# Map stage of a convolution and FFN block: centres of Y1 copied in four blocks and added from PSUM, H16 in two buffers, new orders of the engines' work

### What is the reference?

```python
y = _layernorm(tok2, norm2_w, norm2_b)
y = _gelu(y @ fc1_w + fc1_b)                       # 192 channels
ymap = y.transpose(0, 2, 1).reshape(b, mlp, h, w)
dw = conv_general_dilated(ymap, dw_w, padding=((2, 2), (2, 2)), feature_group_count=mlp)   # 5x5, depthwise
dw = _gelu(dw + dw_b[None, :, None, None])
y = y + dw.reshape(b, mlp, h * w).transpose(0, 2, 1)
tok2 = y @ fc2_w + fc2_b + tok2
...
x = x + conv_block(_ln_c(x))
t = _ln_t(tokens of x)
h = relu(q_acc(q_acc(q_mul(t) @ q_mul(W1).T) + q_mul(b1)))     # fp8 operands, fp16 results, 384 hidden
x = x + q_acc(q_acc(q_mul(h) @ q_mul(W2).T) + q_mul(b2))
```

### Which lines change?

Y1 is laid out in four blocks of 13 windows. SyncE copies the centres of a block as soon as ScalarE has evacuated the block's windows, instead of all of them after the last window. The Gelu of the convolution writes its PSUM bank in place, and VectorE's addition reads that bank and YS and writes Z2; `conv` therefore waits for the addition instead of the Gelu before it takes a bank again. H16 has two buffers. The windows from the twelfth on go through five PSUM banks instead of three. The order of the pieces is another one on TensorE, ScalarE, VectorE, and of one piece on GpSimd and SyncE; STD, RES, RB and VS share buffers. The edits for shared buffers and the last pieces of the orders are cut here.

```diff
-YG, YC = 3, 32
+WBANK = [4 + r % 3 for r in range(12)] + [(0, 1, 4, 5, 6)[(r - 12) % 5] for r in range(12, NG)]
+WFREE = [max([q + 1 for q in range(r) if WBANK[q] == WBANK[r]], default=0) for r in range(NG)]
+WLAST = max(r + 1 for r in range(NG) if WBANK[r] < 3)
+YB = 4
+BW = NWIN // YB
+BR_END = tuple(((b + 1) * BW + 1) // 2 for b in range(YB))
...
-        Y1 = sb("Y1", [128, MLP, NWIN])
-        YS = sb("YS", [128, YG, YC, NWIN])
+        Y1 = sb("Y1", [128, YB, MLP, BW])
+        YS = sb("YS", [128, YB, C, BW])
...
-        H16 = sb("H16", [128, 3, FT], fp16)
+        H16 = sb("H16", [128, 2, 3, FT], fp16)
...
+        def pair_of(r):
+
+            b, i = divmod(2 * r, BW)
+            if i + 1 < BW:
+                return Y1[0:KW, b, :, i:i + 2]
+            step = (MLP - 1) * BW + 1
+            o = b * MLP * BW + i
+            return y1f[0:KW, o:o + 2 * step].rearrange("p (w s) -> p s w", w=2)[:, ::BW, :]
...
-            def centres(u):
-
-                hold(sp, sp_passed, act_win, times(sp, u, NG) + NG if isinstance(u, int) else sp.snap(u * NG + NG))
-                for g in range(YG):
+            def centres(v):
+
+                for b in range(YB):
+                    hold(sp, sp_passed, act_win, v * NG + BR_END[b] if isinstance(v, int) else sp.snap(v * NG + BR_END[b]))
+                    if b == 0 and not isinstance(v, int):
+                        hold(sp, sp_passed, dve_ys, sp.snap(v * NCG))
+                    if b == 0 and isinstance(v, int) and v > 0:
+                        hold(sp, sp_passed, dve_ys, v * NCG)
                     for half in range(2):
                         for ox in range(WX):
                             p0 = (ox + 2) * RI + 2
-                            sp.dma_start(YS[64 * half + ox * RO:64 * half + (ox + 1) * RO, g, :, :],
-                                         Y1[p0:p0 + RO, half * C + g * YC:half * C + (g + 1) * YC, :]).then_inc(ys_loaded[g], 16)
+                            sp.dma_start(YS[64 * half + ox * RO:64 * half + (ox + 1) * RO, b, :, :],
+                                         Y1[p0:p0 + RO, b, half * C:(half + 1) * C, :]).then_inc(ys_loaded, 16)
...
-                centres(u)
...
+                if follow:
+                    centres(u + 1 if isinstance(u, int) else sp.snap(u + 1))
...
-                if follow:
-                    begin(u + 1 if isinstance(u, int) else pool.snap(u + 1))
...
+                if follow:
+                    begin(u + 1 if isinstance(u, int) else pool.snap(u + 1))
...
-                M.matmul(P[0:C, B_VAR2, CV:2 * CV], REP[:, :], VS[0][:, :], start=True, stop=True).then_inc(pe_rep, 1)
+                if not isinstance(v, int) or v > 1:
+                    pe.wait_ge(act_h, v * NF - NF if isinstance(v, int) else pe.snap(v * NF - NF))
+                M.matmul(P[0:C, B_REP2, 0:CV], REP[:, :], VS[:, :], start=True, stop=True).then_inc(pe_rep, 1)
...
-                    pe.wait_ge(act_conv, n12 + (q + 1 - NB_CV))
+                    pe.wait_ge(dve_ys, n12 + (q + 1 - NB_CV))
...
-                                     WC[:, (half * C + c) * MW:(half * C + c + 1) * MW], Y1[0:KW + 1, half * C + c, :], start=True, stop=True)
+                                     WC[:, (half * C + c) * MW:(half * C + c + 1) * MW], Y1[0:KW + 1, :, half * C + c, :], start=True, stop=True)
...
-                    if r >= 3:
-                        pe.wait_ge(act_win, n26 + (r - 2))
+                    if WFREE[r]:
+                        pe.wait_ge(act_win, n26 + WFREE[r])
...
+                beside(var2, v7, 0)
+                ffn(hidden, 1)
+                beside(var2, v7, 1)
                 conv(n12, 0)
-                beside(var2, v7, 0)
+                ffn(output, 0)
+                ffn(hidden, 2)
                 conv(n12, 1)
-                beside(var2, v7, 1)
+                ffn(output, 1)
+                beside(var2, v7, 2)
+                ffn(hidden, 3)
                 conv(n12, 2)
-                ffn(hidden, 1)
-                beside(var2, v7, 2)
+                beside(var2, v7, 3)
+                beside(var2, v7, 4)
+                ffn(output, 2)
+                beside(var2, v7, 5)
+                ffn(hidden, 4)
+                ffn(output, 3)
                 conv(n12, 3)
-                ffn(output, 0)
-                beside(var2, v7, 3)
                 conv(n12, 4)
-                ffn(hidden, 2)
-                beside(var2, v7, 4)
                 conv(n12, 5)
-                ffn(output, 1)
-                beside(var2, v7, 5)
+                beside(var2, v7, 6)
                 conv(n12, 6)
-                beside(var2, v7, 6)
-                ffn(hidden, 3)
                 conv(n12, 7)
-                ffn(output, 2)
                 conv(n12, 8)
-                beside(gather2, v)
-                ffn(hidden, 4)
+                ffn(output, 4)
                 conv(n12, 9)
-                ffn(output, 3)
                 conv(n12, 10)
                 conv(n12, 11)
-                ffn(output, 4)
-
-                if prev:
-                    hold(pe, pe_passed, act_y, o5 + NF)
-                turn(None, n7, n12, 0)
-                turn(v if follow else None, n7, n12, 1)
-                for j in range(NX):
-                    fc2(n7, j)
-                    if j + 2 < NX:
-                        turn(None, n7, n12, j + 2)
-                    beside(spread2, v, v7, j)
-
-                beside(windows, v, v26, 0, 1, 2)
+                beside(gather2, v)
+                pe.wait_ge(act_y, o5 + NF)
+                turn(n7, n12, 0)
+                turn(n7, n12, 1)
+                turn(n7, n12, 2)
+                fc2(n7, 0)
+                beside(spread2, v, v7, 0)
+                beside(spread2, v, v7, 1)
+                fc2(n7, 1)
+                turn(n7, n12, 3)
+                fc2(n7, 2)
+                beside(spread2, v, v7, 2)
+                beside(spread2, v, v7, 3)
+                turn(n7, n12, 4)
+                fc2(n7, 3)
+                turn(n7, n12, 5)
+                beside(spread2, v, v7, 4)
+                fc2(n7, 4)
+                beside(spread2, v, v7, 5)
+                turn(n7, n12, 6)
+                beside(spread2, v, v7, 6)
+                fc2(n7, 5)
+                fc2(n7, 6)
+                beside(windows, v, v26, 0)
+                beside(windows, v, v26, 1)
                 mean3(third, n5, n7, 0)
+                beside(windows, v, v26, 2)
                 mean3(third, n5, n7, 1)
                 beside(windows, v, v26, 3)
+                var3(n5, 0)
                 mean3(third, n5, n7, 2)
-                var3(n5, 0)
                 beside(windows, v, v26, 4)
+                beside(windows, v, v26, 5)
+                beside(windows, v, v26, 6)
+                beside(windows, v, v26, 7)
                 mean3(third, n5, n7, 3)
+                beside(windows, v, v26, 8)
                 var3(n5, 1)
-                beside(windows, v, v26, 5)
+                var3(n5, 2)
                 mean3(third, n5, n7, 4)
-                var3(n5, 2)
-                beside(windows, v, v26, 6)
+                beside(windows, v, v26, 9)
+                beside(windows, v, v26, 10)
                 var3(n5, 3)
-                beside(windows, v, v26, 7)
                 var3(n5, 4)
-                beside(windows, v, v26, 8)
+                beside(windows, v, v26, 11)
+                beside(windows, v, v26, 12)
                 gather3(u)
-                beside(windows, v, v26, *range(9, 18))
+                beside(windows, v, v26, 13)
+                beside(windows, v, v26, 14)
+                beside(windows, v, v26, 15)
+                beside(windows, v, v26, 16)
+                beside(windows, v, v26, 17)
+                beside(windows, v, v26, 18)
+                beside(windows, v, v26, 19)
                 spread3(u, n5, 0)
+                beside(windows, v, v26, 20)
...
-                if j >= 1:
-                    act.wait_ge(dve_h8, n5 + j)
-                A.activation(H16[:, :, :], P[:, B_H:B_H + 3, :], ACT.Copy).then_inc(act_h, 1)
+                if j >= 2:
+                    act.wait_ge(dve_h8, n5 + (j - 1))
+                A.activation(H16[:, j % 2, :, :], P[:, B_H:B_H + 3, :], ACT.Copy).then_inc(act_h, 1)
...
-                    A.activation(Z2[:, :, GP * q:GP * (q + 1)],
-                                 P[:, B_CV + q % NB_CV, 0:GP * NWIN].rearrange("p (c w) -> p w c", w=NWIN), ACT.Gelu).then_inc(act_conv, 1)
+                    p = P[:, B_CV + q % NB_CV, 0:GP * NWIN]
+                    A.activation(p, p, ACT.Gelu).then_inc(act_conv, 1)
...
+                beside(square2, v, v7, 2)
+                ffn(hidden16, 1)
+                beside(square2, v, v7, 3)
+                ffn(out16, 0)
+                ffn(hidden16, 2)
                 convolved(n12, 0)
-                beside(square2, v, v7, 2)
+                ffn(out16, 1)
+                beside(square2, v, v7, 4)
+                ffn(hidden16, 3)
```

(196 more changed lines are left out.)

39 lines of the change are left out of this document (21 added, 18 removed).

### What did one profiled run look like?

One profiled execution on the slowest core, in us unless ns is written; L12 is line 12 of the kernel. 1 busy time (PEld: TensorE's weight loads), 2 busy tenths in 40 slices (PEclk: granted clock), 3 DMA queues, 4 the chain that ended last, 5 costly groups with the idle time before them and its releaser, 6 DMA issues.

```text
span 8307.5 us, 206789 instructions
## 1 busy us (share of the span) xinstructions
PE 7205.1 (87%) x75964; PEld 4439.2 (53%) x75964; DVE 5258.8 (63%) x7973; ACT 4763.8 (57%) x7962; POOL 2585.4 (31%) x2024
## 2 busy tenths in 40 slices
PE   8969999999999999997788888888888888888887
PEld 3335545555445454553665656565565656565654
DVE  6867777777777777776555555555545555555554
ACT  6646655656556565664455656565655555555654
POOL 0013433433433433433123232323232232323232
PEclk9989999999999999998799999999999999999997
DMA  7744444434434444443233333333333333333331
GB/s 210 229 108 100 103 93 97 103 93 104 96 93 104 96 94 102 98 96 87 53 66 64 68 66 66 70 61 68 61 68 62 67 66 64 65 67 64 68 68 38
DMA packets 434304, 715.57 MB, mean 86 GB/s; under 512 B 111226, under 2 KB 353740, under 8 KB 408864
## 3 DMA queue, kind: packets, MB, share of 16 engines
q1 hardware_dynamic: 433809, 708.88, 37.1%
HBM read 395.33 MB, written 166.64 MB: 68 GB/s over the span
## 4 chain that ended last, share of the span: by engine, by line
PE 30%; DVE 9%; issue 7%; ACT 4%; SPq 1%; DVEq 0%; ACTq 0%; DMA 0%; POOLq 0%; POOL 0%
PE P L1309 11%; PE P L1250 6%; DVE Z L1614 6%; PE P L1239 4%; PE P L1259 3%; ACT SQ L1421 1%; PE P L1265 1%; PE P L1226 1%; DVE H L1636 1%; PE P L1288 1%; ACT Z L1457 1%; PE P L1201 1%; ACT L1451 1%; PE P L1216 1%; PE P L1279 1%
## 5 line engine op out<-in xcount | busy, mean ns | idle before, releaser
L820 DVE TENSOR_REDUCE NM<-P 128x4 f32<-128x1024 f32 x1444 | 1766.0, 1223 | 592.5 <-PE P L654 588.0
L768 ACT ACTIVATE PROB<-P 128x1024 f32<-128x1024 f32 x1444 | 1400.2, 1021 | 1025.1 <-PE P L669 1025.1
L1309 PE MATMUL P<-FC,XN 97*126 97x192 f32 x5408 | 1121.0, 355 | 187.7 <-ACT Y L1451 115.7
L1144 POOL TENSOR_TENSOR T<-T,Y 96x512 f16 (+1 forms) x260 | 671.8, 2586 | 1729.8 <-DVE Y L1645 1729.8
L1309 PEld LDWEIGHTS P<-FC,XN 97*126 97x126 f32 x5408 | 946.5, 202 | 285.6 <-issue 154.7
L1451 ACT ACTIVATE Y<-P 126x384 f32<-126x384 f32 x1352 | 752.2, 567 | 525.3 <-PE P L1309 487.2
L669 PE MATMUL P<-QF,KS 32*128 32x256 f32 x11552 | 833.0, 402 | 111.5 <-DVE QF L815 110.5
L669 PEld LDWEIGHTS P<-QF,KS 32*128 32x128 f32 x11552 | 524.5, 185 | 635.4 <-DVE QF L815 572.9
L505 POOL TENSOR_TENSOR Y<-XHS,RNS 96x512 f32<-96x512 f32 x304 | 601.1, 2004 | 815.6 <-DMA RNS<-rnorm 515.8
L677 PE MATMUL P<-PROB,V 128*32 128x256 f32 x11552 | 779.6, 388 | 1.4 <-ACT PROB L768 1.4
L1467 ACT ACTIVATE Z<-P 96x400 f32<-96x400 f32 (+1 forms) x728 | 307.0, 471 | 719.7 <-PE P L1239 719.7
(11 more groups left out here) (150 smaller groups left out, 11289.0 us busy)
## 6 DMA issues: line engine op xcount, KB each, us to landing
YS<-Y SPq DMA_DIRECT2D x1560, 65.0 KB
RBC<-sums SPq DMA_DIRECT2D x456, 160.0 KB, 3.1
X<-x2map SPq DMA_DIRECT2D x52, 1344.0 KB, 8.4
XHS<-xhat SPq DMA_DIRECT2D x76, 768.0 KB, 6.3
RNS<-rnorm SPq DMA_DIRECT2D x38, 1536.0 KB, 9.6
x2map<-XHS SPq DMA_DIRECT2D x76, 768.0 KB
T<-in_x SPq DMA_DIRECT2D x52, 960.0 KB
out<-T SPq DMA_DIRECT2D x52, 960.0 KB, 4.9
```

Source lines behind the costliest of these rows:

```text
L768: A.activation(PROB[:, par, u:u + 2, :], P[:, B_ST[u]:B_ST[u] + 2, :], ACT.Exp, scale=DQ ** -0.5).then_inc(act_exp, 1)
L820: V_.tensor_reduce(NM[:, :, :].rearrange("p a (u d) -> p u a d", d=32)[:, 2 * i:2 * i + 2, :, DQ], P[:, B_S[0]:B_S[0] + 2, :].rearrange("p ...
L1144: G.tensor_tensor(T[:, tch(third, j)], T[:, tch(third, j)], Y16[:, j % 2, :], ALU.add).then_inc(pool_out, 1)
L1309: m = M.matmul(P[0:KW, B_WIN + r % 3, i * MLP:(i + 1) * MLP], xnf[:, RI * WX * w:RI * WX * w + KW], FC1[:, :], start=True, stop=True)
```

### How fast was the old version?

| quantity | value |
|---|---|
| time, median of 3 (lowest to highest) | 8306.09 us (8303.14 to 8338.06) |
| profiled execution: time, span | 8309.31 us, 8307.5 us |
| TensorE matmul busy | 7205.1 us (87%) |
| VectorE busy | 5258.8 us (63%) |
| ScalarE busy | 4763.8 us (57%) |
| GpSimd busy | 2585.4 us (31%) |
| mean granted TensorE clock | 0.939 |
| one strip of the map stage, 6566.20 to 6648.20: TensorE, VectorE, ScalarE busy | 67.61, 43.65, 47.29 us of 82.00 |

### What happened to the run time?

The edit saved 6.6% of the run time.

The changed kernel takes 7760.08 us (median of 4, 7748.27 to 7766.72), a ratio to the kernel before of 0.934 (95% interval 0.931 to 0.936): 550 us less. The profiled execution of the changed kernel took 7760.73 us, with a mean granted clock of TensorE of 0.962.

What follows compares the result with a forecast made beforehand. It took VectorE's late adds, holding TensorE before the turns, as the main bound; 5.5 us there and 2 us in the windows, a little less, made 7 us per strip, times 51 about 350 us: 7950 us, range 7820 to 8150.

Steps and rivals of the forecast that it cites:

- VectorE's late chain held the turns: Before the turns: VectorE starts twelve 1.00 us adds only after var2's last sum; TensorE waits 4.9 and 4.0 us.
- VectorE's adds of the centres, and so the turns, would come 5.5 us earlier: Convolution part: adds end 26 to 27 us after hidden 0 rather than 32.4, 5.5 us less on the path.
- centres in blocks bring little: Loading centres in blocks before the adds: little gain, as the first adds hardly wait for them; no size given.
- one operand in PSUM shortens the add to 0.6 to 0.7 us: VectorE's add, 1005 ns with both operands in SBUF: 0.6 to 0.7 us from PSUM, 4 us less VectorE work.
- the turn part stays as it is: From first turn to first windows matmul: the forecast had no gain for this part.
- five banks save 2 us in the windows: Windows: TensorE waits 2.3 us for ScalarE around std3; five banks after window 12 absorb most, 2 us.

### Why the time fell by more than was predicted

The main cause is that TensorE lost its long waits, ahead of the turns (the transposes of Z2) and ahead of the later windows, and with them the stretches at the lower clock that followed these waits in the turns and the windows. In one strip of each kernel it was idle for 14.4 us before and for 6.9 us now, and busy with the same work for 67.5 and 64.5 us. This took a strip from 81.93 to 71.12 us on average, in nearly equal parts: 3.4 us from the strip's first feed-forward matmul to the first turn (the convolution part), 3.7 from there to the first windows (the turn part), 3.7 in the windows.

- **That VectorE's late chain held the turns, and that a new order frees them: right.** With the convolution part alone put back as it was (old orders, Gelu into SBUF, one buffer for H16), that part went from 29.20 to 32.40 us and the kernel from 7760 to 8007 us.
- **That VectorE's adds of the centres, and so the turns, would come 5.5 us earlier: too much.** The part gained 3.4 us. The reasoning walked through the compute engines and left out SyncE's queue: 40 copies at 0.75 us and 2.5 us to land hold the first add. With two blocks of centres, 20 copies, the part took 27.69 us, 4.9 us less than before, near the forecast, and the kernel 7679 us. It left out the clock too: before, TensorE's granted clock in this part was 1.00 up to the long wait; in a strip of the changed kernel it is 0.89 and 0.88 in the two halves, and in one with two blocks 1.00. TensorE was busy in the part for 21.9, 23.7 and 21.3 us.
- **That centres in blocks bring little: wrong.** That the first adds of the kernel before hardly waited for their data was true, and says nothing about adds that start earlier. With all copies held until the last window the changed kernel took 8665 us, slower than before. Under the old orders of the convolution part, that part was only 0.2 us shorter with the early copies than before: they are a condition of the new order, not a gain of their own.
- **That one operand in PSUM shortens the add to 0.6 to 0.7 us: wrong.** It took 0.87 us from PSUM and 0.86 us (median) with both operands in SBUF, with the old convolution part put back; what shortened it from 0.96 us was the layout of the centres in four blocks (with two it took 0.97). The price was borrowed from a multiply with other access patterns. The new add matters in another way: with the add alone put back in SBUF the kernel took 7917 us. The convolutions then no longer wait for adds, and TensorE's idle time comes as one wait of 4.1 us, behind which the granted clock is 0.65 up to the first turn, where the changed kernel has 1.00: 7.8 us instead of 5.1 for the same work.
- **That the turn part stays as it is: the step that failed most, 3.7 us a strip.** The forecast's sum has no term for it. Two things were left out. Before, TensorE was busy for 1.28 of the 9.66 us ahead of the turns and then ran 5.6 us at a granted clock of 0.54, that is nearly all at 1.2 of its two levels of 1.2 and 2.4 GHz; the changed kernel has 1.00 there. With the old convolution part put back, and so this idle time, the turn part with its new order took 1.67 us more, its first 4.5 us at 0.60. And the last two `fc2` now stand behind the last `spread2`, so the windows don't wait 1.4 us for the last `scale2`; with the old order of this part put back it took 1.62 us more, at a granted clock of 1.00. The remaining 0.4 us have no run of their own.
- **That five banks save 2 us in the windows: right in mechanism, too small.** The part gained 3.7 us. The wait for ScalarE around `std3` (the square root of the second normalization) fell from 2.3 to 0.8 us, but the wait's price is more than itself: before, the 16 matmuls behind it took 4.54 us, where 16 in a row take 2.77 at the upper level, which is 1.8 us more for the clock. With three banks again this part took 27.4 us in strips where the clock held, and up to 34.7 us where it fell; 30.95 on average, against 26.08.

GpSimd's additions lasted longer beside adds from SBUF. The page SBUF — State Buffer of the Trainium skill, section "SBUF: two separate sides", says that a VectorE operation with two SBUF inputs and a GpSimd operation that reads SBUF exclude each other on a shared pair of ports. The trace agrees in kind: the same GpSimd addition took 1.16 us beside adds from PSUM and 3.24 us beside adds from SBUF. It was off the path: the VectorE step that TensorE waited for ended 23.9 us into the strip, in the changed kernel 24.1.

That the forecast was off by the turn part alone is luck. The two terms it had, 5.5 and 2 us, summed to 7 with some taken off, and the two parts gained 7.1, but the one was too large by 2.1 us and the other too small by 1.7. With nothing from the turns the kernel would have taken some 7950 us, the forecast.

The page TensorE: Matmul & The Clock Gate of the Trainium skill, Part 1, says that throttled is the default and activity releases it. That idleness precedes a fall agrees with the strips shown here: the wait of 9.7 us with little work ahead of the turns before (0.54 behind it), 4.1 us with the add in SBUF (0.65), 2.1 us with three banks (0.50). That work releases it again was seen only in part: before, the clock was 1.00 again behind the first 5.6 us of the turns, but with three banks it was 0.50 for 15.4 us in which TensorE was never without work. Why it stayed there is open.

### What carries over to other kernels?

Price a wait of TensorE by the wait and by the matmuls behind it: read the granted clock of the stretch after it, and count what those matmuls would take at the upper level. When an order is changed so that work starts earlier, list all that this work needs, queues that issue DMAs included, and ask when each will be there at the new time; "it hardly waits for it" holds only for the old time. And look whether an engine's idle time comes in one piece: with the add in SBUF one wait of 4.1 us cost 2.7 us behind it, where a wait of 1.06 us in the same place cost nothing, although short waits earlier in the strip of the changed kernel went with a granted clock of 0.89.

### What did the runs show of the hardware?

The add of 416 columns took 0.87 us in the changed kernel and 0.97 us with two blocks (medians); before, with YS in runs of 52 windows, 0.96 us. The blocks of 13 windows make YS's runs along the windows shorter, and its channels lie 52 bytes apart instead of 104 or 208, while the source of the other operand, PSUM or SBUF, made no difference (0.87 and 0.86 us). That the distance in memory is what counts is an inference; no run changed it alone.

A copy of centres takes 0.71 us of SyncE's queue whether it moves 65.0 KB (before), 48.8 KB (after) or 97.5 KB (with two blocks), so the number of copies counts and not their size.
